# A three-layer interaction network in 9 pairs of tiles instead of 8, the outer two half as wide, with GpSimd's gathers spread between its products

## The chip, the cores and the metric

The kernel runs on one core of a Trainium2 chip. The metric is device time in microseconds (us) of one execution. The engines are named as the profile names them: PE (TensorE, matrix products), DVE (VectorE), ACT (ScalarE), POOL (GpSimd) and SP (SyncE, which only issues transfers here).

## The reference

512 samples each look up one row of 16 numbers in each of 32 tables (`e`: 512 x 32 x 16). Three layers follow; each multiplies every one of the 32 fields with every row of the layer before it, element by element over the 16 numbers, and mixes the products with a weight matrix into 64 rows. The sums over the 16 numbers, with a dense context beside them, go through three small dense layers (the "top").

```python
x0 = xk = embeddings                      # (512, 32, 16)
for W in (W0, W1, W2):                    # 32 x 32 x 64, then 32 x 64 x 64 twice
    xk = relu(einsum('bmd,bhd,mhk->bkd', x0, xk, W))
    outs.append(sum(xk, axis=2))
h = concatenate([outs..., dense_ctx])     # 208
h = max(h @ W_top1 + b_top1, 0); h = max(h @ W_top2 + b_top2, 0)
y = h @ W_top3
```

## The kernel before

The samples are cut into 16 tiles of 32, worked on in 8 pairs; the two tiles of a pair are called t=0 and t=1. A tile has 32 x 16 = 512 columns. A stage is a layer of one pair, written here as (n,p): (0,p) is the first layer of pair p, (1,p) and (2,p) the next two.

**Rows.** POOL gathers the table rows with indirect transfers (`gather`, L281 to L291), 128 rows each, 8 for a tile, so 16 for a pair and 128 in all. When a tile's 8 have landed, SP stores the tile to DRAM twice (`store_x0`, L223). When both tiles of the pair are stored, SP loads them back in three layouts: `h_form` (L233), and `r0_forms` and `r1_forms` (L247, L254), 1 MB a tile each, which hold the 32 fields rotated against each other. SP does this in the order: store t=0, store t=1, h, r0, r1, pair after pair.

**Products.** DVE multiplies a left operand in PSUM (`left`) with four slots of `r0_forms` or `r1_forms` at a time (L493; 2048 columns, a unit is one such product for each tile). PE multiplies each slot with its weights and sums into `result[n]` (L543), the two tiles side by side. POOL makes some of the products of layers 1 and 2 itself (L304, two slots a product, `z_pool`), 4 of 16 slots in (1,p) and 2 in (2,p) for p < 5. ACT turns `result[n]` into `x_sb` with a Relu (L361) and copies operands into `left` (L337, L346).

**Between the stages.** The left operand of layers 1 and 2 comes from `x_sb` of the layer before in two halves: PE copies one with `select` (L577), ACT fetches the other with a transfer (`load_xj1`, L373, into `xj1_forms`). POOL's products of (1,p) wait for this second one, so for the Relu of (0,p).

**Order.** The order on each engine is written out by hand. DVE and PE run (0,0), (1,0), (0,1), (1,1), (0,2), (2,0), (1,2), (0,3), (2,1), (1,3), (0,4), and so on: between (0,p-1) and (0,p) stand (2,p-3) and (1,p-1). POOL gathers 5 tiles (40 gathers) at the start, and then 8 more behind the products of each stage (L315 to L323). By this the last gathers of pair p stand behind the products of (2,p-3) and ahead of those of (1,p-1).

**The top.** The first six pairs go through the three dense layers while PE works on the last two pairs (`early`, 384 columns), the last two pairs at the end (`late`, 128 columns).

Of the kernel before, what the change touches and what calls it, by code (L numbers as in the profile page):

```python
# [14 lines left out]
TB = 32  # L15
C = TB * D
NP = B // (2 * TB)
G = M // 4
# [6 lines left out]
LATE = (NP - EARLY) * 2 * TB  # L25
# [22 lines left out]
HALVES_FIRST = 5  # L48


def pool_chunks(n, p):

    if p < 5:
        return 4 if n == 1 else 2
    return {(1, 5): 4, (2, 5): 6, (1, 6): 4, (2, 6): 6, (1, 7): 4, (2, 7): 4}[n, p]


def form_buffer(n, p):

    return 0 if n == 1 or p == NP - 1 else 1  # L60

# [41 lines left out]

def vector_after(stage):

    return VECTOR_BEFORE[stage] + len(vector_units(*stage))
# [6 lines left out]
def build(nc, table, ids, base, w0, w0_mirror, not_twice, w12, select, dense, w_top1, b_top1, w_top2, b_top2, w_top3,  # L113
          out):
    x0_dram = nc.dram_tensor("x0_rows", (NP, 2, ROWS, C), F32).ap()

    with ExitStack() as ctx:
# [5 lines left out]

        ids_all = sb("ids_all", [128, NP * 2, G], I32)
        table_base = sb("table_base", [128, G], I32)
        row_index = sb("row_index", [128, NP * 2 * G], I32)
        gathered_rows = sb("gathered_rows", [128, GATHERED, G, D])
# [13 lines left out]
        d_sums = sb("d_sums", [128, 3, NP * TB])  # L141
# [14 lines left out]

        top_in = from_spare(2 * 2 * NP * TB).rearrange("p (f t c) -> p f t c", f=2, t=2)
        hidden1 = from_spare(N1 * EARLY * 2 * TB).rearrange("p (k c) -> p k c", k=N1)
        hidden2 = from_spare(N2 * EARLY * 2 * TB).rearrange("p (k c) -> p k c", k=N2)
        late1 = from_spare(N1 * LATE).rearrange("p (k c) -> p k c", k=N1)  # L160
        late2 = from_spare(N2 * LATE).rearrange("p (k c) -> p k c", k=N2)
        y_sb = h_form[0:1, 0]
# [48 lines left out]

        def left_copies(stage, t):

            return 2 * STAGE_AT[stage] + t + 1

        @block.sync
        def _(sp):
            def store_x0(p, t):

                sp.wait_ge(rows_gathered[p][t], 16 * G)  # L220
                for copy in range(2):
                    rows = x0_dram[p, t, M * copy:M * copy + M]
                    sp.dma_start(rows.rearrange("(g m) (b d) -> (m b) g d", m=4, d=D),  # L223
                                 gathered_rows[:, (2 * p + t) % GATHERED]
                                 ).then_inc(x0_stored[p][t], 16)

            def load_h(p, t):
# [5 lines left out]
                sp.dma_start(h_form[:, t], x0_dram[p, t, 0:H].unsqueeze(1).broadcast_to([H, DELTAS, C])  # L233
                             ).then_inc(h_loaded[t], 16)

            def rotated(p, t, q):
                rows = x0_dram[p, t]
                return bass.AP(tensor=rows.tensor, offset=rows.offset + (16 * q + 1) * C,
                               ap=[[C, H], [4 * C, DELTAS], [1, 4 * C]])

            def load_r0(p, t):
# [5 lines left out]
                sp.dma_start(r0_forms[:, p % R0_SLOTS, t].rearrange("p s c -> p (s c)"), rotated(p, t, 0)  # L247
                             ).then_inc(r0_loaded[p % R0_SLOTS][t], 16)

            def load_r1(p, t):  # L250
# [3 lines left out]
                sp.dma_start(r1_forms[:, p % R1_SLOTS, t].rearrange("p s c -> p (s c)"), rotated(p, t, 1)  # L254
# [19 lines left out]
            for k, samples in enumerate((slice(0, EARLY * 2 * TB), slice(EARLY * 2 * TB, B))):  # L274
                sp.wait_ge(y_ready, k + 1)
                sp.dma_start(out[samples].rearrange("b o -> o b"), y_sb[:, samples]).then_inc(y_stored, 16)
# [3 lines left out]
        def _(pool):  # L280
            def gather(half):  # L281
                p, t = divmod(half, 2)
                if half >= GATHERED:
                    before = divmod(half - GATHERED, 2)
                    pool.wait_ge(x0_stored[before[0]][before[1]], 32)
                for g in range(G):
                    at = half * G + g
# [5 lines left out]
            def products(n, p):  # L293
                for k, (q, s0, s1) in enumerate(pool_units(n, p)):
                    forms = (r0_forms[:, p % R0_SLOTS], r1_forms[:, p % R1_SLOTS])[q]
                    unit = POOL_BEFORE[n, p] + k
                    for t in range(2):
# [4 lines left out]
                        if unit >= NZP and t == 0:  # L302
                            pool.wait_ge(z_pool_used, unit - NZP + 1)
                        nc.gpsimd.tensor_tensor(  # L304
                            z_pool[:, unit % NZP, t], forms[:, t, s0:s1],
                            xj1_forms[form_buffer(n, p)][:, t].unsqueeze(1).broadcast_to([128, s1 - s0, C]),
                            ALU.mult
                        ).then_inc(z_pool_ready, 1)

            pool.wait_ge(ids_loaded, 32)  # L310
            nc.gpsimd.tensor_tensor(row_index[:].rearrange("p (k g) -> p k g", g=G), ids_all[:],
                                    table_base[:].unsqueeze(1).broadcast_to([128, NP * 2, G]), ALU.add
                                    ).then_inc(index_ready, 1)
# [12 lines left out]
        def _(act):  # L326
# [6 lines left out]
            def copy_h(p):  # L333
                for t in range(2):
                    act.wait_ge(h_loaded[t], 16 * (p + 1))
                    left_free((0, p), t)
                    nc.scalar.activation(left[:, t, 1], h_form[:, t], ACT.Copy).then_inc(left_copied, 1)  # L337
                    if p > 0:
                        act.wait_ge(z_square_used, p)
                    nc.scalar.activation(z_square[:, t], h_form[:, t], ACT.Square).then_inc(z_square_ready, 1)  # L340

            def copy_xj1(n, p):
                for t in range(2):
                    act.wait_ge(xj1_loaded[form_buffer(n, p)][t], 16 * form_loads(n, p))
                    left_free((n, p), t)
                    nc.scalar.activation(left[:, t, 1], xj1_forms[form_buffer(n, p)][:, t], ACT.Copy  # L346
                                         ).then_inc(left_copied, 1)

            def relu(n, p):
# [11 lines left out]
                nc.scalar.activation(x_sb[n][:], result[n][:], ACT.Relu).then_inc(x_ready[n], 1)  # L361
# [348 lines left out]
```

## Time and profile before

| | |
|---|---|
| median of 3 runs | 379.4 us (375.63 to 386.6) |
| the profiled execution's own time | 375.85 us |
| its span, first to last instruction | 374.0 us, so 1.85 us lie around it |
| PE busy | 301.2 us |
| DVE busy | 270.4 us |
| POOL busy | 258.3 us |
| ACT busy | 59.9 us |

Busy is the time in which an engine runs an instruction, not a wait; the gaps of about 0.3 us between two gathers on POOL do not count. The times below are counted from the first instruction. A timeline row gives start, duration, engine, line, operation, the tile that is written and those that are read; for several like instructions one row, with their count behind an x. In square brackets stands how long the engine was idle before and what ended it. "SPq" and "ACTq" are transfers that SP and ACT issue.

### The profile page before, as it was taken

Reading aid. Unit: us, or ns where it says so; the run is one execution under the profiler, and the core shown is the slowest. Engines: PE = TensorE matmul, PEld = TensorE weight load, DVE = VectorE, ACT = ScalarE, POOL = GpSimd, SP = SyncE. Lnnn points to the kernel's source line nnn. Section 1 sums busy time; section 2 is a strip of 40 time slices with the busy share of each in tenths; the row PEclk is TensorE's granted clock in tenths of the full one; section 3 lists DMA queues with packets and bytes.
Section 4 is the critical chain, followed back from the end, with each engine's and each line's share of the span. In section 5 each row is a group of like instructions: output and inputs, shape, how many; then the busy total and the mean of one; then the engine's idle time right before and its main releaser. Section 6 shows DMA issues by size and latency. Waiting matters only on the chain.

```text
span 374.0 us, 3518 instructions
## 1 busy us (share of the span) xinstructions
PE 301.2 (81%) x1320; PEld 99.2 (27%) x1320; DVE 270.4 (72%) x152; ACT 59.9 (16%) x111; POOL 258.3 (69%) x191
## 2 busy tenths in 40 slices
PE   0000702794999999999999999999999999998996
PEld 0000200231333333232322333233323333332434
DVE  0021002964999989998999999999999799847301
ACT  1011000121111031012201220122032013113012
POOL 5777750971978888797989888897909579809000
PEclk9999965798799999999999999999999999999999
DMA  7358489006924296349438824863590201200000
GB/s 224 61 158 290 113 271 315 1 7 140 416 84 76 22 351 223 69 96 356 148 62 246 338 26 76 326 242 69 151 393 36 56 10 52 56 0 2 0 0 0
DMA packets 50773, 51.99 MB, mean 139 GB/s; under 512 B 37474, under 2 KB 40036, under 8 KB 46532
## 3 DMA queue, kind: packets, MB, share of 16 engines
q1 hardware_dynamic: 40340, 39.92, 32.1%
q10 hardware_dynamic: 6320, 10.79, 10.8%
q0 software_dynamic: 4096, 1.06, 2.6%
q8 instruction: 10, 0.16, 0.2%
q14 instruction: 7, 0.06, 0.0%
HBM read 41.26 MB, written 2.10 MB: 116 GB/s over the span
## 4 chain that ended last, share of the span: by engine, by line
PE 40%; DVE 21%; issue 15%; DMA 7%; another core or an unknown queue 7%; POOL 6%; ACT 2%; SPq 1%; DVEq 0%; ACTq 0%; POOLq 0%
PE result L543 33%; DVE z_vector L493 20%; POOL gathered_rows L288 6%; PE left L577 3%; DMA r_forms<-x_rows 3%; DMA gathered_rows<-table,row_index 2%; DMA xj_forms<-x_sb 1%; DVE d_sums L472 1%; PE result L592 1%; PE y_psum L592 1%; PE result L598 1%; PE y_psum L598 1%; DMA x_rows<-gathered_rows 1%; ACT x_sb L361 1%
## 5 line engine op out<-in xcount | busy, mean ns | idle before, releaser
L493 DVE TENSOR_TENSOR z_vector<-left,r_forms 128x2048 f32<-128x2048 f32 (+1 forms) x122 | 256.1, 2161 | 73.4 <-PE left L577 42.2
L543 PE MATMUL result<-z_vector,w_sb 128*64 128x512 f32 x920 | 210.2, 608 | 52.7 <-issue 38.8
L304 POOL TENSOR_TENSOR z_pool<-r_forms,xj_forms 128x1024 f32<-128x1024 f32 x58 | 136.0, 2379 | 47.0 <-DMA xj_forms<-x_sb 29.5
L288 POOL DMA_INDIRECT gathered_rows<-table,row_index x128 | 121.7, 951 | 37.4 <-issue 36.6
L543 PEld LDWEIGHTS result<-z_vector,w_sb 128*64 128x64 f32 x920 | 66.6, 140 | 191.1 <-issue 171.4
L543 PE MATMUL result<-z_pool,w_sb 128*64 128x512 f32 x232 | 53.3, 599 | 0.0
L361 ACT ACTIVATE x_sb<-result 128x512 f32<-128x512 f32 x24 | 14.4, 598 | 183.8 <-PE result L543 140.7
L577 PE MATMUL left<-x_sb,select_sb 64*128 64x512 f32 x64 | 19.0, 672 | 16.5 <-ACT x_sb L361 16.5
L472 DVE TENSOR_REDUCE d_sums<-x_sb 128x32 f32<-128x512 f32 x24 | 16.1, 678 | 19.7 <-ACT x_sb L361 19.7
L543 PEld LDWEIGHTS result<-z_pool,w_sb 128*64 128x64 f32 x232 | 15.4, 136 | 35.4 <-issue 35.1
L346 ACT ACTIVATE left<-xj_forms 128x512 f32<-128x512 f32 x32 | 18.1, 595 | 17.9 <-DMA xj_forms<-x_sb 11.0
L337 ACT ACTIVATE left<-h_form 128x512 f32<-128x512 f32 x16 | 9.6, 602 | 65.0 <-DVE z_vector L493 39.2
L577 PEld LDWEIGHTS left<-x_sb,select_sb 64*128 64x128 f32 x64 | 5.0, 192 | 29.6 <-issue 28.0
L340 ACT ACTIVATE z_square<-h_form 128x512 f32<-128x512 f32 x16 | 9.8, 613 | 0.0
L543 PE MATMUL result<-z_square,w_sb 128*64 128x512 f32 x32 | 8.2, 592 | 0.0
L499 DVE TENSOR_TENSOR w_sb<-w_sb,w_extra 128x192 f32<-128x192 f32 x1 | 0.4, 358 | 4.5 <-DMA fold_mask<-not_twice 4.5
L377 ACT ACTIVATE r_forms<-d_sums 64x192 f32<-64x192 f32 (+1 forms) x11 | 3.4, 312 | 1.0 <-DVE d_sums L472 0.8
L543 PEld LDWEIGHTS result<-z_square,w_sb 128*64 128x64 f32 x32 | 2.4, 137 | 4.5 <-issue 4.5
L645 PE MATMUL left<-r_forms,w_top_sb 128*128 128x128 f32 (+1 forms) x16 | 2.1, 280 | 1.7 <-ACT r_forms L377 1.7
L592 PE MATMUL y_psum<-r_forms,w_top_sb 128*128 128x384 f32 (+1 forms) x8 | 3.1, 512 | 0.0
L592 PE MATMUL result<-r_forms,w_top_sb 128*128 128x384 f32 (+1 forms) x8 | 3.1, 512 | 0.0
L598 PE MATMUL y_psum<-r_forms,w_top_sb 128*128 128x384 f32 x8 | 2.8, 499 | 0.0
(32 smaller groups left out, 26.0 us busy)
## 6 DMA issues: line engine op xcount, KB each, us to landing
r_forms<-x_rows SPq DMA_DIRECT2D x32, 1024.0 KB, 10.2
xj_forms<-x_sb ACTq DMA_DIRECT2D x32, 256.0 KB
h_form<-x_rows SPq DMA_DIRECT2D x16, 256.0 KB
gathered_rows<-table,row_index POOLq DMA_INDIRECT x128
x_rows<-gathered_rows SPq DMA_DIRECT2D x32, 64.0 KB, 2.5
w_sb<-w ACTq DMA_DIRECT2D x1, 1024.0 KB, 5.4
w_top_sb<-w_top ACTq DMA_DIRECT2D x1, 512.0 KB
w_top_sb<-w_top ACTq DMA_DIRECT2D x1, 256.0 KB
```

Source lines behind the costliest of these rows:

```text
L288: nc.gpsimd.indirect_dma_start(gathered_rows[:, half % GATHERED, g], None, table, bass.IndirectOffsetOnAxis(ap=row_index[:, at:at + 1], ax ...
L304: nc.gpsimd.tensor_tensor(z_pool[:, unit % NZP, t], forms[:, t, s0:s1], xj1_forms[form_buffer(n, p)][:, t].unsqueeze(1).broadcast_to([128, ...
L337: nc.scalar.activation(left[:, t, 1], h_form[:, t], ACT.Copy).then_inc(left_copied, 1)
L340: nc.scalar.activation(z_square[:, t], h_form[:, t], ACT.Square).then_inc(z_square_ready, 1)
L346: nc.scalar.activation(left[:, t, 1], xj1_forms[form_buffer(n, p)][:, t], ACT.Copy).then_inc(left_copied, 1)
L361: nc.scalar.activation(x_sb[n][:], result[n][:], ACT.Relu).then_inc(x_ready[n], 1)
L472: nc.vector.tensor_reduce(d_sums[:, n, p * TB:p * TB + TB], x_sb[n][:].rearrange("p (b d) -> p b d", d=D), AXIS.X, ALU.add).then_inc(x_sum ...
L493: nc.vector.tensor_tensor(z_vector[:, unit % NV, t, 0:s1 - s0], left[:, t, bank].unsqueeze(1).broadcast_to([128, s1 - s0, C]), forms[:, t, ...
L543: done = nc.tensor.matmul(result[n][K * t:K * t + K], weights, z[:, t], start=first, stop=last)
L577: done = nc.tensor.matmul(left[:, t, 0], select_sb[K * t:K * t + K], x_sb[n - 1][K * t:K * t + K], start=True, stop=True)
L592: done = nc.tensor.matmul(bank[:, 0:EARLY * 2 * TB], w_top1_sb[0:rows, half, 128 * k:128 * k + 128], top_in[0:rows, half, :, 0:EARLY * TB] ...
L598: done = nc.tensor.matmul(bank[:, 0:EARLY * 2 * TB], w_top2_sb[:, n, 128 * (k - N1):128 * (k - N1) + 128], hidden1[:, n], start=n == 0, st ...
```

## The change

Pairs are no longer all alike. `SAMPLES` gives 16 samples a tile to the first and the last pair and 32 to the seven between, so there are 9 pairs. A tile of 16 samples has 256 columns, 4 gathers, 0.5 MB of `r0_forms`, and all its products, matrix products and copies are half as wide. The first 7 pairs are now the early ones (416 columns), the last two the late ones (96).

POOL's share of the products changes a little: none in (1,0), 2 slots in (1,1), 4 in (2,5) and (2,8), 6 in (2,6) and (2,7), else as before. The gathers get another order:

- 24 gathers at the start, which are those of pairs 0 and 1 (half a pair and a whole one);
- 16 more, those of pair 2, in fours: the first four once PE has signalled the first `select`, each further four after one more unit of DVE's products has been consumed by PE;
- the other 88 in groups of two or three, one behind each of POOL's own products from (1,1) on.

```diff
+SAMPLES = [16] + [32] * 7 + [16]
+NP = len(SAMPLES)
+GATHERS = [M * _n // 128 for _n in SAMPLES for _t in range(2)]
-HALVES_FIRST = 5
+GATHERS_FIRST = 40
 def pool_chunks(n, p):
-    if p < 5:
-        return 4 if n == 1 else 2
-    return {(1, 5): 4, (2, 5): 6, (1, 6): 4, (2, 6): 6, (1, 7): 4, (2, 7): 4}[n, p]
+    few = {(1, 0): 0, (1, 1): 2, (2, 5): 4, (2, 6): 6, (2, 7): 6, (2, 8): 4}
+    return few.get((n, p), 4 if n == 1 else 2)
+def gathers_behind(products):
+    return GATHERS_FIRST + 8 * (products - 1) // 3, GATHERS_FIRST + 8 * products // 3
...
                         nc.gpsimd.tensor_tensor(
-                            z_pool[:, unit % NZP, t], forms[:, t, s0:s1],
+                            z_pool[:, unit % NZP, t, :, 0:columns(p)], r_form(q, p, t)[:, s0:s1],
...
+                        behind = gathers_behind(POOL_BEFORE[n, p] * 2 + 2 * k + t + 1)
+                        gather(behind[0], behind[1])
...
-            for half in range(HALVES_FIRST):
-                gather(half)
-            half = HALVES_FIRST
+            gather(0, 24)
+            pool.wait_ge(selected, 1)
+            for k in range(4):
+                gather(24 + 4 * k, 28 + 4 * k)
+                pool.wait_ge(z_vector_used, k + 2)
             for n, p in STAGES:
-                if n > 0:
-                    products(n, p)
-                    if half < 2 * NP:
-                        gather(half)
-                        half += 1
+                products(n, p)
```

The other edits follow from the widths: slices `0:columns(p)`, a packed view of `r0_forms` and `r1_forms` (`r_form`), `START[p]` in place of `TB * p`, a `table_base` of 128 columns instead of 8, and `y_sb` by tile and sample.

POOL's order at the start of the program, before. `x0_stored_p0_t0` is the store of pair 0's tile t=0; gathers write `gathered_rows`, products `z_pool`.

```order
L288 DMA gathered_rows<-table,row_index 128x16 [waits index_ready]
L288 DMA gathered_rows<-table,row_index 128x16 x31
L288 DMA gathered_rows<-table,row_index 128x16 [waits x0_stored_p0_t0]
L288 DMA gathered_rows<-table,row_index 128x16 x7
L304 TENSOR_TENSOR z_pool<-r_forms,xj_forms 128x1024 [waits xj1_loaded0_t0,r0_loaded_0_t0,r1_loaded_0_t0]
L304 TENSOR_TENSOR z_pool<-r_forms,xj_forms 128x1024 [waits xj1_loaded0_t1,r0_loaded_0_t1,r1_loaded_0_t1]
L304 TENSOR_TENSOR z_pool<-r_forms,xj_forms 128x1024 x2
```

POOL's order at the same place now.

```order
L311 DMA gathered_rows<-table,row_index 128x16 [waits index_ready]
L311 DMA gathered_rows<-table,row_index 128x16 x23
L311 DMA gathered_rows<-table,row_index 128x16 [waits x0_stored_p0_t0,selected]
L311 DMA gathered_rows<-table,row_index 128x16 x3
L311 DMA gathered_rows<-table,row_index 128x16 [waits z_vector_used]
L311 DMA gathered_rows<-table,row_index 128x16 x3
L311 DMA gathered_rows<-table,row_index 128x16 [waits x0_stored_p0_t1,z_vector_used]
L311 DMA gathered_rows<-table,row_index 128x16 x3
L311 DMA gathered_rows<-table,row_index 128x16 [waits z_vector_used]
L311 DMA gathered_rows<-table,row_index 128x16 x3
L326 TENSOR_TENSOR z_pool<-r_forms,xj_forms 128x1024 [waits r0_loaded_1_t0,xj1_loaded0_t0,r1_loaded_1_t0,z_vector_used]
```

The unbroken run of 40 gathers is one of 24; four fours follow that wait for PE, and the first product is now that of (1,1).

POOL's order in the middle of the program, around the gathers of pair 4 (tile t=1, the gathers from `waits x0_stored_p2_t1` on), before: two products of (2,1), eight gathers, four products of (1,3).

```order
L304 TENSOR_TENSOR z_pool<-r_forms,xj_forms 128x1024 [waits xj1_loaded1_t0,z_pool_used,r0_loaded_1_t0,r1_loaded_1_t0]
L304 TENSOR_TENSOR z_pool<-r_forms,xj_forms 128x1024 [waits xj1_loaded1_t1,r0_loaded_1_t1,r1_loaded_1_t1]
L288 DMA gathered_rows<-table,row_index 128x16 [waits x0_stored_p2_t1]
L288 DMA gathered_rows<-table,row_index 128x16 x7
L304 TENSOR_TENSOR z_pool<-r_forms,xj_forms 128x1024 [waits xj1_loaded0_t0,z_pool_used,r0_loaded_0_t0,r1_loaded_0_t0]
L304 TENSOR_TENSOR z_pool<-r_forms,xj_forms 128x1024 [waits xj1_loaded0_t1,r0_loaded_0_t1,r1_loaded_0_t1]
L304 TENSOR_TENSOR z_pool<-r_forms,xj_forms 128x1024 [waits z_pool_used]
```

The same tile's gathers now, with the same products around them.

```order
L326 TENSOR_TENSOR z_pool<-r_forms,xj_forms 128x1024 [waits xj1_loaded1_t0,z_pool_used,r0_loaded_1_t0,r1_loaded_1_t0]
L311 DMA gathered_rows<-table,row_index 128x16 x3
L326 TENSOR_TENSOR z_pool<-r_forms,xj_forms 128x1024 [waits xj1_loaded1_t1,r0_loaded_1_t1,r1_loaded_1_t1]
L311 DMA gathered_rows<-table,row_index 128x16 [waits x0_stored_p2_t1]
L311 DMA gathered_rows<-table,row_index 128x16
L326 TENSOR_TENSOR z_pool<-r_forms,xj_forms 128x1024 [waits xj1_loaded0_t0,z_pool_used,r0_loaded_0_t0,r1_loaded_0_t0]
L311 DMA gathered_rows<-table,row_index 128x16 x3
L326 TENSOR_TENSOR z_pool<-r_forms,xj_forms 128x1024 [waits xj1_loaded0_t1,r0_loaded_0_t1,r1_loaded_0_t1]
L311 DMA gathered_rows<-table,row_index 128x16 x3
L326 TENSOR_TENSOR z_pool<-r_forms,xj_forms 128x1024 [waits z_pool_used]
```

Six of the tile's eight gathers have moved behind the first two products of (1,3), which wait for `xj1_loaded0`. So it is for every pair from 3 to 7.

## Rows read from the trace of the kernel before

**Rows 1.** The page: busy tenths of PE and POOL in 40 slices of the span.
```profile
PE   0000702794999999999999999999999999998996
...
POOL 5777750971978888797989888897909579809000
```

**Rows 2.** Windows: start:end, length, busy (instructions) by engine, granted clock, DMA.
```profile
91.00:97.60 6.60, 4.06 (x10) 1.24 (x12) 6.60 (x4) 1.20 (x2) 4.74 (x3) 0.50 0.97 346
175.00:275.00 100.00, 98.07 (x446) 30.91 (x442) 99.28 (x54) 17.00 (x31) 84.09 (x62) 1.00 0.60 183
```

**Rows 3.** Timeline of the start: gathers 8, 24 and 40, pair 0's products.
```profile
12.54 0.94 POOL L288 DMA_INDIRECT gathered_rows<-table,row_index  x1 [0.30 <-issue]
...
25.39 2.29 DVE L493 TENSOR_TENSOR z_vector<-left,r_forms 128x2048 f32<-128x2048 f32 x1 [20.33 <-DMA r_forms<-x_rows]
...
32.55 0.95 POOL L288 DMA_INDIRECT gathered_rows<-table,row_index  x1 [0.31 <-issue]
...
52.56 0.94 POOL L288 DMA_INDIRECT gathered_rows<-table,row_index  x1 [0.30 <-issue]
...
60.07 0.60 ACT L361 ACTIVATE x_sb<-result 128x512 f32<-128x512 f32 x1 [26.95 <-remote]
```

**Rows 4.** Timeline of PE from 36 us.
```profile
38.07 6.06 PE L543 MATMUL result<-z_vector,w_sb 128*64 128x512 f32 x16 [38.07 <-issue]
43.95 1.04 PE L543 MATMUL result<-z_square,w_sb 128*64 128x512 f32 x4
...
93.54 6.92 PE L543 MATMUL result<-z_vector,w_sb 128*64 128x512 f32 x22 [4.59 <-DVE z_vector L493]
```

**Rows 5.** Timeline of DVE, pairs 0 to 2.
```profile
62.93 8.88 DVE L493 TENSOR_TENSOR z_vector<-left,r_forms 128x2048 f32<-128x2048 f32 x4 [25.00 <-PE left L577]
...
72.33 8.87 DVE L493 TENSOR_TENSOR z_vector<-left,r_forms 128x2048 f32<-128x2048 f32 x4
89.00 8.88 DVE L493 TENSOR_TENSOR z_vector<-left,r_forms 128x2048 f32<-128x2048 f32 x4 [7.80 <-PE left L577]
...
98.98 17.67 DVE L493 TENSOR_TENSOR z_vector<-left,r_forms 128x2048 f32<-128x2048 f32 x8
```

**Rows 6.** Timeline of the Relu of (0,1) and POOL's first product of (1,1).
```profile
87.17 0.60 ACT L361 ACTIVATE x_sb<-result 128x512 f32<-128x512 f32 x1 [3.69 <-PE result L543]
...
92.86 9.33 POOL L304 TENSOR_TENSOR z_pool<-r_forms,xj_forms 128x1024 f32<-128x1024 f32 x4 [7.99 <-DMA xj_forms<-x_sb]
```

**Rows 7.** Timeline of POOL: last gather of pair 4; two products, gather behind.
```profile
159.71 0.95 POOL L288 DMA_INDIRECT gathered_rows<-table,row_index  x1 [0.30 <-issue]
...
213.90 4.71 POOL L304 TENSOR_TENSOR z_pool<-r_forms,xj_forms 128x1024 f32<-128x1024 f32 x2
218.77 0.98 POOL L288 DMA_INDIRECT gathered_rows<-table,row_index  x1 [0.16 <-issue]
```

**Rows 8.** Timeline of DVE: ends of (0,3), (0,4), (0,7); a two-slot unit.
```profile
141.68 2.29 DVE L493 TENSOR_TENSOR z_vector<-left,r_forms 128x2048 f32<-128x2048 f32 x1 [0.41 <-issue]
...
177.98 2.29 DVE L493 TENSOR_TENSOR z_vector<-left,r_forms 128x2048 f32<-128x2048 f32 x1 [0.71 <-issue]
...
275.82 8.88 DVE L493 TENSOR_TENSOR z_vector<-left,r_forms 128x2048 f32<-128x2048 f32 x4
...
294.59 2.35 DVE L493 TENSOR_TENSOR z_vector<-left,r_forms 128x1024 f32<-128x1024 f32 x2
```

**Rows 9.** Timeline of ACT: the Relus of (0,4) and (0,7); last gather of pair 3 on POOL.
```profile
125.78 0.94 POOL L288 DMA_INDIRECT gathered_rows<-table,row_index  x1 [0.30 <-issue]
...
185.53 0.60 ACT L361 ACTIVATE x_sb<-result 128x512 f32<-128x512 f32 x1 [2.21 <-PE result L543]
...
291.44 0.60 ACT L361 ACTIVATE x_sb<-result 128x512 f32<-128x512 f32 x1 [2.69 <-PE result L543]
```

**Rows 10.** The chain that ended last: start, length, engine and line.
```profile
103.67 18.18 PE result L543 x84
```

**Rows 11.** Timeline of PE: the first matmuls of the top's late part.
```profile
367.22 2.05 PE L645 MATMUL left<-r_forms,w_top_sb 128*128 128x128 f32 x16 [1.71 <-ACT r_forms L377]
```

More of the change, by code:

```diff
@@ L14 @@
 B, M, D, K = 512, 32, 16, 64
[L15 to L18, printed above, removed]
+SAMPLES = [16] + [32] * 7 + [16]
+NP = len(SAMPLES)
+START = [sum(SAMPLES[:_p]) for _p in range(NP + 1)]
+C = max(SAMPLES) * D
+GATHERS = [M * _n // 128 for _n in SAMPLES for _t in range(2)]
+GATHERS_BEFORE = [sum(GATHERS[:_k]) for _k in range(2 * NP + 1)]
 ROWS = 2 * M
@@ L24 @@
 EARLY = NP - 2
-LATE = (NP - EARLY) * 2 * TB
+EARLY_COLUMNS, LATE = 2 * START[EARLY], 2 * (START[NP] - START[EARLY])
 NV = 3
@@ L280, in _, with gather @@
         def _(pool):
[L281 to L287, printed above, removed]
+            rows = [(half, g) for half in range(2 * NP) for g in range(GATHERS[half])]
+            def gather(first, end):
+                for half, g in rows[first:end]:
+                    p, t = divmod(half, 2)
+                    if half >= GATHERED and g == 0:
+                        before = divmod(half - GATHERED, 2)
+                        pool.wait_ge(x0_stored[before[0]][before[1]], 32)
+                    at = GATHERS_BEFORE[half] + g
                     nc.gpsimd.indirect_dma_start(
@@ L539, in _, with side_by_side @@
         def _(pe):
-            def side_by_side(n, weights, z, first, last):
+            def side_by_side(n, p, weights, z, first, last):
                 for t in range(2):
-                    done = nc.tensor.matmul(result[n][K * t:K * t + K], weights, z[:, t], start=first, stop=last)
+                    done = nc.tensor.matmul(result[n][K * t:K * t + K, 0:columns(p)], weights, z[:, t, 0:columns(p)],
+                                            start=first, stop=last)
                 return done
@@ L576, in select @@
                 for t in range(2):
-                    done = nc.tensor.matmul(left[:, t, 0], select_sb[K * t:K * t + K],
-                                            x_sb[n - 1][K * t:K * t + K], start=True, stop=True)
+                    done = nc.tensor.matmul(left[:, t, 0, 0:columns(p)], select_sb[K * t:K * t + K],
+                                            x_sb[n - 1][K * t:K * t + K, 0:columns(p)], start=True, stop=True)
                 done.then_inc(selected, 1)
@@ L673 @@
     starts = np.cumsum([0] + [t.shape[0] for t in tables[:-1]]).astype(np.int32)
-    base = np.repeat(starts.reshape(G, 4).T, TB, axis=0)
-    ids = a["ids"].reshape(NP, 2, TB, G, 4).transpose(4, 2, 0, 1, 3).reshape(128, NP * 2, G)
+    ids, base = [], []
+    for p in range(NP):
+        for t in range(2):
+            first, gathers = B // 2 * t + START[p], GATHERS[2 * p + t]
+            rows = a["ids"][first:first + SAMPLES[p]].T.reshape(gathers, 128)
+            ids.append(rows.T)
+            base.append(np.repeat(starts, SAMPLES[p]).reshape(gathers, 128).T)
+    ids, base = np.concatenate(ids, axis=1), np.concatenate(base, axis=1)
     h, d = np.arange(128) // DELTAS, np.arange(128) % DELTAS
```

129 lines of the change are left out of this document (69 added, 60 removed).

## The prediction

> **What bounds the kernel now.** I read the page's slices first, then the windows, then the timelines of each engine, and the chain of waits last, to see which wait ends last in each stage. In the slices PE works in hardly more than one of the first seven (65 us) and is full from the eleventh to the end; POOL is busy without a break from the eleventh to the 29th [rows 1]. So the span has three parts.
>
> The start: a pair needs 16 gathers before it can begin, and a gather costs POOL 1.25 us (16 of them lie between 32.55 and 52.56) [rows 3]. Pair 0's tile t=0 is multiplied at 25.39 and PE is through with (0,0) at 44.99, yet the Relu that waits only for PE's signal begins at 60.07 [rows 3, 4]. That is 15.1 us after PE, and 6.6 us after POOL's last gather of the first run, which ended at 53.50. DVE and PE stand still until 62.93 [rows 5].
>
> The middle: from 175 to 275 us DVE works 99.28 of 100, PE 98.07 and POOL 84.09 without the gaps between its gathers [rows 2]. I write E(p) for the end of DVE's second product of (0,p). E(3) is 143.97 and E(7) 284.70, so a pair takes 140.73 / 4 = 35.2 us [rows 8]. The three engines are nearly even, and none has much slack.
>
> The tail: from E(7) = 284.70 to the end at 374.0, 89.3 us, PE works through what is left.
>
> **The change, step by step.** *Start.* Pair 0 now needs 8 gathers. Its tile t=1 ends with gather 8, as t=0 did before, so its product can begin where t=0's began, at 25.4; its rows are half as long, which may save up to 2 us more. I take 25. A half-wide product costs what a two-slot unit costs today, 2.35 / 2 = 1.2 us [rows 8], so DVE is done at 26.2. PE's 20 matmuls took 6.92 us [rows 4]; at half the columns that is 3.5, or up to 4.6 if all run at the lower clock. I take 4.5: 30.7. The late signal is not explained by any row; I only see that the Relu came 6.6 us after the run of gathers. The run now ends with gather 24 at 33.5 [rows 3]. Bounds: prompt, 30.8; as late as before behind PE, 45.8; as late as before behind the gathers, 40.1. I take 38.5, nearest to the last. From Relu to DVE's first product of (1,0) it was 2.86 us [rows 3, 5], of which a half-wide select saves 1: DVE starts at 40.4 instead of 62.93.
>
> (1,0) is now all DVE's: 8 half products and a sum, 9.8 us; (0,1) 4.5. E(1) is 54.7 instead of 81.20 [rows 5]. From there to (1,1) it is 7.8 us as before [rows 5], 62.5. (1,1) took 14.4 us (to the end of the first two of the products that begin at 98.98) and gets two slots more (2.35) [rows 5, 8], less 0.3 for a shorter sum: 78.9. With (0,2) E(2) is 83.4. Before it was 107.8 (half of the eight products that begin at 98.98) [rows 5]. The start gains 24.4 us. POOL's fours of gathers end at 40.4 + 4 x 5.0 and some 0.7 of waits, 61; the rows of pair 2 need 17.2 to 19.6 us from there (worked out below), 78 to 81, so they are hidden, with 2 to 5 us to spare. Behind those waits stand only these gathers and POOL's products of (1,1), which wait for a later Relu anyway.
>
> *Middle.* Here the change puts a wait in the path. Of each later tile t=1, six gathers now stand behind POOL's first two products of (1,p-1), and these wait for the Relu of (0,p-1). So pair p's rows hang on pair p-1's first layer, and (0,p) on DVE hangs on pair p's rows: a loop that has to go round once a pair. Its length, from E(p-1) to E(p):
>
> - E to Relu: DVE ends (0,4) at 180.27, the Relu begins at 185.53: 5.3 [rows 8, 9]. PE had no backlog there.
> - Relu to POOL's product, through the transfer of `xj_forms`: 87.17 to 92.86, 5.7; POOL had waited 7.99 us for it [rows 6].
> - POOL's two products 4.71, and behind each 0.16 and three gathers (two steps of 1.25, and 0.97): 12.0 [rows 3, 7].
> - Last gather's end to E: pair 3's ends at 126.72, E(3) is 143.97, so 17.2; pair 4's 160.66 to 180.27, 19.6 [rows 7 to 9]. In both DVE waited for the rows, so this is what landing, storing, loading and two products take. I take 17.2, since gathers in small groups press less on the transfers.
>
> Sum 40.2, with the other end 42.5. DVE needs 35.2 a pair, so DVE waits 5 us in front of each (0,p), and PE with it. Before, these gathers stood ahead of the same products and hung on no Relu of (0,p-1), so the loop was not closed. POOL itself has time: between its last gather of one pair and the products of (1,p-1) lie four products and ten gathers, 22 us of the 40. The loop holds from E(2) to E(7), five times: 201. The waits of PE's signals behind long runs of gathers go away, but in the middle no Relu but that of (0,p-1) is on the path, and its 5.3 has none in it. E(7) is 83.4 + 201 = 284.4, where before it was 284.7: the whole gain of the start is given back.
>
> *Tail.* Pair 8's gathers stand behind products 31 to 33, of (1,6) and (2,5); they are issued well ahead. What is left behind E(7) is as before, and half a pair more: 156 matmuls a pair (20 in the first layer, 64 in each other, 8 for select) at 18.18 / 84 = 0.2164 us [rows 10], halved, 16.9. No row shows a matmul of 256 columns. The nearest narrow one is 128 columns wide and takes 2.05 / 16 = 0.128 us [rows 11]; midway on the line from there to 0.2164 a half-wide one would take some 0.157 instead of 0.108, 7.7 us more for the half pair. I take the half, because those narrow ones do not run side by side in twos as a pair's tiles do, and keep the 7.7 for the range. PE had 1.5 us of backlog at E(7) before (Relu of (0,7) 6.74 behind it instead of 5.3) [rows 8, 9], and has none now. The top's early part grows by 8% in columns and its late part shrinks by a quarter; I count them even. 89.3 + 16.9 - 1.5 = 104.7.
>
> The span is 284.4 + 104.7 = 389.1, and with the 1.85 around it 391.0, against 375.85 in the profiled execution of before (4% more) and 379.4 in the median (3%).
>
> Counted at nothing: the wider `table_base` (its load lies beside that of `ids`), the ninth pair's additional Relus and copies (ACT is busy 16%), and its additional transfers (smaller ones, in the tail, where the slices of PE are full without them). Without that cover it would be a few tenths each.
>
> **The clock.** Where PE had stood still for 4.59 us ahead of 93.54, the clock in 91.0 to 97.6 was 0.50, so 1.2 GHz; from 97.6 on, with no such gap, 1.00 [rows 2, 4]. In the loop PE would stand still for some 5 to 6 us ahead of each (0,p). If the 20 matmuls of (0,p) run at 1.2 GHz, each turn grows by up to 20 x 0.2164 = 4.3 us. The Trainium skill (TensorE: Matmul & The Clock Gate, "HAM oscillation — how this bites in real kernels") tells of a kernel that waits for a transfer in every turn of its loop and starts every turn at the lower clock. By that rule each of the five turns would pay; the trace agrees in the one place just named.
>
> **Rivals.**
> - *The rows come in time* (the other side). If the loop is under 35.2, DVE stays full and the start's gain is kept: 83.4 + 5 x 35.2 + 104.7 = 364.1, so 366. It decides when the four terms are 5 us shorter. For it: 17.2 was taken beside long runs of gathers, and 5.7 beside a burst of loads. Against it: none of the four has a shorter row, and POOL's 12.0 is pure work. 2 in 10.
> - *Half of it*: loop of 37 to 38, 373 to 379, no change that can be told. 1.3 in 10.
> - *The clock falls in each turn*: up to 5 x 4.3 more, 401 to 412. 1.7 in 10.
> - *The signals stay late at the start*, 15 us behind PE although fewer gathers run: 45.8 instead of 38.5, so 7 us more, 398; without the start's gain at all, 400 and over. 0.7 in 10. That signals come at once would be 8 less, 383.
>
> **How the numbers follow.** The forecast, the loop at 38 to 42.5 with the start between its bounds, holds 380 to 400: 4.3 in 10. I predict 391. With the rivals, 367 to 405 leaves out about 1 in 10 at each end. A measurement of this kernel tells about 2% from no change, so 372 to 387 counts as the same: faster 0.2; same 0.25 (half of the loop, and the lower end of the forecast); slower 0.55.
>
> **What would show it.** In the profile after: the first Relu near 38 to 40, select and (1,0) 20 us earlier; E(2) near 83; then on DVE an idle time of 5 us and more in front of every (0,p) from p = 3 to 7, ended by `r_forms`, the first of them longest (some 11 us, because (0,3) alone also pays for the start being ahead); on POOL an idle time ended by `xj_forms` in front of each first product of (1,p); E(7) near 284; PE's clock at 1.2 GHz behind some of the gaps. The prediction is wrong if DVE is full from (1,1) to (0,7), or if the rows of pair p land before DVE ends (1,p-1); then the last gather or the loads were quicker than the rows show, and the time is near 366.

## The result and the profile after

| | before | after |
|---|---|---|
| median of 10 runs each, us | 377.66 (375.63 to 386.6) | 399.48 (394.17 to 404.38) |
| ratio, after to before | | 1.054, 95% interval 1.049 to 1.060 |
| profiled execution, its span, us | 375.85, 374.0 | 400.76, 398.2 |
| E(2), end of DVE's second product of (0,2) | 107.9 | 86.3 |
| E(2) to E(7) | 176.8 | 205.2 |
| tail, E(7) to the end of the span | 89.3 | 106.6 |

The changed kernel is slower by 5.4%. The profiled execution of after was one of its slower ones, 1.3 us above the median. Of its span 21.5 us went away at the start, 28.4 came in the middle and 17.3 in the tail: 24.2 more.

The page of after: busy tenths of PE and DVE in 40 slices, and two of the costliest groups (line, operation, count, busy, mean ns, idle time before and what ended most of it).

```profile
PE   0032573999866999399959997899979999999896
...
DVE  0020764999909995699949993999499997696201
...
L516 DVE TENSOR_TENSOR z_vector<-left,r_forms 128x2048 f32<-128x2048 f32 (+1 forms) x140 | 261.4, 1924 | 89.7 <-DMA r_forms<-x_rows 57.0
...
L326 POOL TENSOR_TENSOR z_pool<-r_forms,xj_forms 128x1024 f32<-128x1024 f32 (+1 forms) x60 | 130.6, 2191 | 74.1 <-DMA xj_forms<-x_sb 60.1
```

PE was full from the eleventh slice on in [rows 1], and DVE in the window of [rows 2]; now DVE drops once a pair, in about every fourth slice, first to nothing and then to 3 to 6 tenths, and PE drops in the same slice or the next. DVE stood idle 57.0 us until rotated forms (`r_forms`) came (37.9 of them between E(2) and E(7), the rest at the start), POOL 60.1 us until the other operand (`xj_forms`) came. DVE's timeline in the middle shows where (the bracket is the idle time before, and what ended it).

```profile
204.14 2.29 DVE L516 TENSOR_TENSOR z_vector<-left,r_forms 128x2048 f32<-128x2048 f32 x1 [5.90 <-DMA r_forms<-x_rows]
206.77 2.29 DVE L516 TENSOR_TENSOR z_vector<-left,r_forms 128x2048 f32<-128x2048 f32 x1 [0.34 <-DMA r_forms<-x_rows]
...
245.63 2.29 DVE L516 TENSOR_TENSOR z_vector<-left,r_forms 128x2048 f32<-128x2048 f32 x1 [6.15 <-DMA r_forms<-x_rows]
...
286.63 2.29 DVE L516 TENSOR_TENSOR z_vector<-left,r_forms 128x2048 f32<-128x2048 f32 x1 [5.63 <-DMA r_forms<-x_rows]
```

These are the first products of (0,5), (0,6) and (0,7); ahead of (0,3) and (0,4) it waited 10.29 and 8.29. From E(4) to E(7) a pair took (284.70 - 180.27) / 3 = 34.8 us in [rows 8]; now it takes (291.56 - 167.82) / 3 = 41.2. One turn of what holds it, in the chain of work that ended last (start, length, what):

```profile
206.77 2.30 DVE z_vector L516
...
209.12 6.23 PE result L566 x20
...
215.37 0.61 ACT x_sb L384
...
216.00 3.77 DMA xj_forms<-x_sb
...
219.99 1.45 POOL z_pool L326
...
226.02 2.38 POOL z_pool L326
...
231.10 3.98 DMA gathered_rows<-table,row_index
...
239.49 8.79 DMA r_forms<-x_rows
...
248.29 2.30 DVE z_vector L516
```

DVE's last product of (0,5), PE's sums of it, the Relu, the transfer for layer 1, POOL's first two products of (1,5) with three gathers behind each, the landing of the last gather, the load of pair 6's rotated forms, DVE's last product of (0,6). It ends where it began, one pair on.

The start in after, from the timeline: PE's last four records for (0,0), POOL's last gather of the run of 24, the first Relu, ACT's copy of tile t=1's `xj_forms` for (1,0), and the Relus of (1,0) and (0,1).

```profile
30.02 1.10 PE L566 MATMUL result<-z_square,w_sb 128*64 128x256 f32 x4
...
32.74 0.95 POOL L311 DMA_INDIRECT gathered_rows<-table,row_index  x1 [0.31 <-issue]
...
37.98 0.38 ACT L384 ACTIVATE x_sb<-result 128x256 f32<-128x256 f32 x1 [14.71 <-remote]
...
47.65 0.39 ACT L368 ACTIVATE left<-xj_forms 128x256 f32<-128x256 f32 x1 [3.20 <-DMA xj_forms<-x_sb]
...
63.39 0.87 ACT L384 ACTIVATE x_sb<-result 128x256 f32<-128x256 f32 x2 [10.59 <-remote]
```

### The profile page after: what moved, and what is told of

Read it like the earlier page. It is cut to its first block, busy times and chain, and to the rows that moved or that the text cites. A ratio compares the mean times of both kernels' runs of the same rounds, so it can differ in the third digit from the quotient of the medians.

```text
span 398.2 us, 3914 instructions
## 1 busy us (share of the span) xinstructions
PE 316.3 (79%) x1476; PEld 112.5 (28%) x1476; DVE 275.8 (69%) x173; ACT 62.2 (16%) x122; POOL 253.8 (64%) x193
## 4 chain that ended last, share of the span: by engine, by line
PE 35%; DMA 22%; POOL 13%; issue 12%; another core or an unknown queue 6%; DVE 5%; ACT 2%; SPq 2%; ACTq 0%; POOLq 0%; DVEq 0%
PE result L566 29%; DMA r_forms<-x_rows 9%; POOL gathered_rows L311 8%; DMA xj_forms<-x_sb 6%; POOL z_pool L326 5%; DMA gathered_rows<-table,row_index 5%; DVE z_vector L516 5%; DMA x_rows<-gathered_rows 2%; PE left L601 2%; ACT x_sb L384 1%; SPq L242 1%; PE result L616 1%; PE y_psum L616 1%; PE result L622 1%
## 5 line engine op out<-in xcount | busy, mean ns | idle before, releaser
L566 PE MATMUL result<-z_vector,w_sb 128*64 128x512 f32 (+1 forms) x1056 | 225.1, 578 | 65.1 <-DVE z_vector L516 34.6
L326 POOL TENSOR_TENSOR z_pool<-r_forms,xj_forms 128x1024 f32<-128x1024 f32 (+1 forms) x60 | 130.6, 2191 | 74.1 <-DMA xj_forms<-x_sb 60.1
L566 PEld LDWEIGHTS result<-z_vector,w_sb 128*64 128x64 f32 x1056 | 78.4, 145 | 208.0 <-issue 150.4
L566 PE MATMUL result<-z_pool,w_sb 128*64 128x512 f32 (+1 forms) x240 | 52.7, 577 | 3.7 <-POOL z_pool L326 3.7
L384 ACT ACTIVATE x_sb<-result 128x512 f32<-128x512 f32 (+1 forms) x27 | 14.8, 550 | 184.3 <-PE result L566 144.9
L496 DVE TENSOR_REDUCE d_sums<-x_sb 128x32 f32<-128x512 f32 (+1 forms) x27 | 16.6, 617 | 22.0 <-ACT x_sb L384 22.0
L601 PE MATMUL left<-x_sb,select_sb 64*128 64x512 f32 (+1 forms) x72 | 19.1, 609 | 9.5 <-ACT x_sb L384 9.5
L368 ACT ACTIVATE left<-xj_forms 128x512 f32<-128x512 f32 (+1 forms) x36 | 19.0, 549 | 37.1 <-DVE z_vector L516 18.1
L359 ACT ACTIVATE left<-h_form 128x512 f32<-128x512 f32 (+1 forms) x18 | 10.0, 554 | 70.9 <-DMA h_form<-x_rows 54.7
L362 ACT ACTIVATE z_square<-h_form 128x512 f32<-128x512 f32 (+1 forms) x18 | 10.2, 566 | 0.0
```

Source lines behind the costliest of these rows:

```text
L326: nc.gpsimd.tensor_tensor(z_pool[:, unit % NZP, t, :, 0:columns(p)], r_form(q, p, t)[:, s0:s1], xj1_forms[form_buffer(n, p)][:, t, 0:colum ...
L359: nc.scalar.activation(left[:, t, 1, 0:columns(p)], h_rows, ACT.Copy).then_inc(left_copied, 1)
L362: nc.scalar.activation(z_square[:, t, 0:columns(p)], h_rows, ACT.Square).then_inc(z_square_ready, 1)
L368: nc.scalar.activation(left[:, t, 1, 0:columns(p)], xj1_forms[form_buffer(n, p)][:, t, 0:columns(p)], ACT.Copy).then_inc(left_copied, 1)
L384: nc.scalar.activation(x_sb[n][:, 0:columns(p)], result[n][:, 0:columns(p)], ACT.Relu).then_inc(x_ready[n], 1)
L496: nc.vector.tensor_reduce(d_sums[:, n, START[p]:START[p + 1]], x_sb[n][:, 0:columns(p)].rearrange("p (b d) -> p b d", d=D), AXIS.X, ALU.ad ...
```

## Experiments

E(p) is worked out from DVE's timeline of each run, in us; the tail is the span less E(7). Eleven kernels ran, in four groups; the median of the kernel before beside them was 377.7, 378.1, 379.9 and 380.5.

| run | E(1) | E(2) | E(3) | E(4) | E(5) | E(6) | E(7) | tail | median |
|---|---|---|---|---|---|---|---|---|---|
| before | 81.2 | 107.9 | 144.0 | 180.3 | 215.1 | 249.9 | 284.7 | 89.3 | 377.7 |
| after | 56.0 | 86.3 | 124.6 | 167.8 | 209.1 | 250.6 | 291.6 | 106.6 | 399.5 |
| `ahead1` | 56.8 | 86.3 | 118.7 | 157.3 | 192.1 | 228.4 | 263.6 | 106.7 | 371.9 |
| `ahead2` | 54.9 | 86.0 | 119.1 | 158.6 | 193.5 | 228.3 | 263.1 | 107.1 | 372.7 |
| `old_cut_closed` | 81.9 | 122.3 | 163.8 | 205.9 | 247.0 | 288.0 | 328.3 | 88.8 | 418.7 |
| `old_cut_open` | 81.6 | 113.7 | 160.5 | 195.3 | 230.1 | 264.9 | 299.7 | 89.3 | 390.0 |
| `grouped` | 55.0 | 87.0 | 116.6 | 151.1 | 185.9 | 220.7 | 255.5 | 107.1 | 364.6 |
| `grouped40` | 74.3 | 101.6 | 134.2 | 168.7 | 203.5 | 238.4 | 273.2 | 107.1 | 382.1 |
| `dummies8` | 57.5 | 86.2 | 127.4 | 167.5 | 207.5 | 247.3 | 287.0 | 110.1 | 399.7 |
| `dummies5` | 56.7 | 86.1 | 123.2 | 164.7 | 204.4 | 244.5 | 284.2 | 106.6 | 393.4 |

### Opening the loop: `ahead2` and `ahead1`

The theory is that pair p's last gathers stand behind the products that wait for pair p-1's Relu. Moving each group of gathers earlier by one or two products changes no amount of work.

```diff
 def gathers_behind(products):
-    return GATHERS_FIRST + 8 * (products - 1) // 3, GATHERS_FIRST + 8 * products // 3
+    ahead = 2
+    behind = [GATHERS_FIRST + 8 * (j + ahead) // 3 if j else GATHERS_FIRST for j in (products - 1, products)]
+    return behind[0], behind[1]
```

With two, pair p's last gather is ahead of (1,p-1)'s products; `ahead1` is the same with `ahead = 1`, and three gathers stay behind the first of them.

> The changed kernel with one edit: each group of gathers stands two of POOL's products earlier, so that the last gather of pair p comes behind (2,p-3) and ahead of both products of (1,p-1), as before the change; cut, waits at the start and number of groups are those of the change. Theory (the loop through POOL's products of (1,p-1) sets the time of the middle): without its 12.1 us on POOL the loop is 29 us, shorter than DVE's 35.2 us a pair; E(2) stays near 86, E(3) near 114, E(7) near 255, and with a tail of 106.6 the time is 360 to 370 us. Rival (the half-wide pairs or the splitting of the gathers cost the time): the time stays within 1% of the changed kernel's 399 us.

> The changed kernel with the gathers one product earlier: three gathers of pair p instead of six stand behind products of (1,p-1), all behind the first one. Theory: the loop loses one product and three gathers, 6.1 us of 41.0, and is 34.9 us, as long as DVE's own 35.2 us; DVE waits 0 to 2 us in front of (0,p), time 362 to 374 us, nearly that of two products earlier. Rival (waits add up with the place of the gathers, no threshold): half way, 380 to 384 us.

Measured: 372.7 us (ratio to before 0.988, 0.983 to 0.993) and 371.9 (0.987, 0.981 to 0.992). From E(4) on a pair takes 34.8 us in `ahead2`, as in [rows 8], and 35.4 in `ahead1`. With half of the gathers still behind the Relu the loop was just short enough: below DVE's own time it costs next to nothing, and above it all of the difference. That is a threshold; half of the way gave all of the gain. The window from E(5) to E(7) of `ahead2` (busy of PE, PE's weight loads, DVE, ACT and POOL, then the clock):

```profile
193.45:263.07 69.62, 68.80 (x314) 21.92 (x312) 69.62 (x39) 12.44 (x22) 59.34 (x44) 1.00 0.58 178
```

DVE is busy for all of 69.62 us. `ahead2` was 3 us slower than the range I gave: from E(2) to E(4) it took 72.7 us, where `grouped` (below) takes 64.1. Its waits from 80 to 142 us name the place (waited for, us in total, times, longest):

```profile
PE result L568 <- POOL z_pool L328: 8.1, 2, 4.4
```

A run of eight gathers had come between POOL's two products of (1,1) (68.7 and 80.9), PE waited 4.4 us for the second, DVE for PE; the other wait of PE, 3.7, was for a product of (1,2), between the gathers in twos and threes. Gathers between products cost where PE is waiting for POOL, as at the start, and nothing where POOL runs ahead.

### Closing the loop in the old cut: `old_cut_closed` and `old_cut_open`

The kernel before, with its 8 pairs of 32 samples (the old cut of the samples into pairs) and its gathers spread behind the products.

```diff
                         ).then_inc(z_pool_ready, 1)
+                        j = POOL_BEFORE[n, p] * 2 + 2 * k + t + 1
+                        gather(HALVES_FIRST * G + 8 * max(0, j - 1 - 3) // 3, HALVES_FIRST * G + 8 * max(0, j - 3) // 3)
...
-                    if half < 2 * NP:
-                        gather(half)
-                        half += 1
```

`old_cut_open` has 1 in place of each 3 of `- 3`.

> The kernel before, eight pairs of 32 samples and its run of 40 gathers at the start, with only its later gathers spread in twos and threes so that six gathers of each tile t=1 stand behind the first two products of (1,p-1). Theory: the same loop of some 41 us holds from E(2) = 108 to E(7), so E(7) is near 313, and with a tail of 89 us the time is 398 to 408 us, slower than before by 5 to 8%. Rival (the cut costs the time): within 2% of the kernel before, 374 to 384 us.

> The kernel before with its later gathers spread in twos and threes, but the last gather of pair p still ahead of the products of (1,p-1). Theory: spreading by itself costs nothing, the middle stays at DVE's 35.2 us a pair: 372 to 380 us, no change that can be told. Rival (the splitting itself costs): 385 us and over.

Measured: 418.7 us (ratio 1.108, 1.103 to 1.114) and 390.0 (1.033, 1.028 to 1.037), both slower than expected. The loop itself came out as in after: six turns of 40.2 to 42.1 us closed, 34.8 open from E(3) on. DVE's first products of (0,5) and (0,6) when closed:

```profile
242.12 2.29 DVE L490 TENSOR_TENSOR z_vector<-left,r_forms 128x2048 f32<-128x2048 f32 x1 [5.78 <-DMA r_forms<-x_rows]
...
283.10 2.29 DVE L490 TENSOR_TENSOR z_vector<-left,r_forms 128x2048 f32<-128x2048 f32 x1 [5.69 <-DMA r_forms<-x_rows]
```

So the loop needs neither the new cut nor the new start. I had missed that here pair 2 is in it too (one turn more). The open kernel's 390.0 us is in the range of its rival, that the splitting costs; but the cost lies at the start alone, where spread gathers stretch POOL's products of (1,0) and (1,1) while PE waits for them, 3.2 and 9.0 us: E(2) 113.7 against 107.9, E(3) 160.5 against 144.0. The longer of the two waits:

```profile
121.39 3.68 PE L540 MATMUL result<-z_pool,w_sb 128*64 128x512 f32 x8 [9.04 <-POOL z_pool L304]
```

### The cut without the spreading: `grouped`

```diff
-                        behind = gathers_behind(POOL_BEFORE[n, p] * 2 + 2 * k + t + 1)
-                        gather(behind[0], behind[1])
...
+            issued = GATHERS_FIRST
             for n, p in STAGES:
                 products(n, p)
+                if pool_units(n, p):
+                    gather(issued, issued + 8)
+                    issued += 8
```

> The new cut and the new start stay; GpSimd's gathers stand eight in a row behind all products of a stage, as in the kernel before (behind (1,1): 40 to 47, behind (2,0): 48 to 55, and so on), so pair p's last gather stands ahead of (1,p-1)'s products. Theory (what the change lost is the spreading alone, which put six of pair p's gathers behind (1,p-1)'s first two products and so closed a loop): no loop, about 34.8 us a pair on VectorE from E(2) = 86 on, E(7) 261 to 266, tail 106.7, so 369 to 374 us. Rival (rows of eight bring TensorE's late signals back, and these cost time in the middle): 1 to 4 us in each of five turns, 376 to 392 us.

Measured: 364.6 us (363.6 to 365.1), ratio to before 0.964 (0.958 to 0.969): 8.7% under after and 3.6% under before, the best of all. What DVE waited for between E(2) and E(7) in before, in after and here (one row of each kernel's waits):

```profile
DVE z_vector L493 <- DMA r_forms<-x_rows: 1.6, 2, 1.0
```

```profile
DVE z_vector L516 <- DMA r_forms<-x_rows: 37.9, 10, 10.3
```

```profile
DVE z_vector L518 <- remote: 2.7, 1, 2.7
```

The spreading alone makes the whole loss: 34.9 us lie between `grouped` and after. Of these `ahead2` wins 26.8 back by the place of the gathers alone. Rows of eight gathers cost little in the middle: one wait of 2.7 us in the turn from E(2) to E(3), 2.2 us behind a row of eight, and none in the four turns after it; the rival is out. It is some 5 us faster than I expected, since from E(2) to E(3) there stands the half-wide (2,0): that turn is 29.6, and I had counted a whole pair.

### The cut without the new start: `grouped40`

```diff
-            gather(0, 24)
-            pool.wait_ge(selected, 1)
-            for k in range(4):
-                gather(24 + 4 * k, 28 + 4 * k)
-                pool.wait_ge(z_vector_used, k + 2)
+            gather(0, 40)
```

> The run grouped (new cut, eights behind all products of a stage) with the start of the kernel before: gathers 0 to 39 in one row. It tells the cut from the start. Theory (the new start is worth the whole gain of that run; the new cut alone is worth nothing, as its tail is 17 us longer and the first Relu still waits for the end of the first row): E(1) 74, E(2) 101 to 103, then 34.8 a pair, E(7) 275 to 278, tail 106.7: 382 to 388 us, against 364.6 with the new start. Rival (the cut itself gains, by less work ahead of the first product and behind the last): 365 to 375 us.

Measured: 382.1 us, ratio 1.014 (1.002 to 1.025). The narrow outer pairs, with POOL's changed share of the products, gain nothing by themselves: with them E(2) is 6.3 us earlier than before and E(2) to E(7) 5.2 shorter, but the tail is 17.8 longer. The 17.5 us between the medians of this and `grouped` belong to the shorter first run of gathers.

### TensorE's late signals: `first40` and `first8`

Both are the changed kernel with another start: 40 gathers in one row as above, or

```diff
-            gather(0, 24)
+            gather(0, 8)
             pool.wait_ge(selected, 1)
-            for k in range(4):
-                gather(24 + 4 * k, 28 + 4 * k)
-                pool.wait_ge(z_vector_used, k + 2)
+            gather(8, 40)
```

> The changed kernel with gathers 0 to 39 issued in one row at the start, without the waits for VectorE's and TensorE's signals. Theory of the signals (TensorE's signal is seen only when the row of gathers ends): the row ends near 55 us, so the first Relu starts at 54 to 62 us (38.0 in the changed kernel) although TensorE's matmuls still end near 31. Rival (the signal is late by a fixed 7 us or for the traffic of the start): Relu at 36 to 40.

> The changed kernel with only gathers 0 to 7 at the start; 8 to 39 follow in one row when the first select matmuls have signalled. Theory of the signals (late only while a row of gathers runs): nothing is gathered while TensorE works on (0,0), so the first Relu starts within 1.5 us of its matmuls' end, near 32 us; the next pair's rows come some 20 us later, E(1) near 72 to 78, so slower than the changed kernel by 5 to 15 us. Rival (late for another reason): Relu still near 38.

One run each: 414.1 and 417.4 us. `first40`: PE's last records for (0,0), the last gather of the row, the Relu that waits for PE alone.

```profile
31.64 1.10 PE L561 MATMUL result<-z_square,w_sb 128*64 128x256 f32 x4
...
52.60 0.94 POOL L311 DMA_INDIRECT gathered_rows<-table,row_index  x1 [0.30 <-issue]
...
57.41 0.38 ACT L379 ACTIVATE x_sb<-result 128x256 f32<-128x256 f32 x1 [32.51 <-issue]
```

`first8`: the same Relu with no gather running; then the last record of (1,0) on PE, ACT's last work ahead of the Relu of (1,0), DVE's first product of (0,1), the last gather of the row of 32 (32.31 to 71.94), and the Relu of (1,0).

```profile
30.01 0.76 PE L563 MATMUL result<-z_square,w_sb 128*64 128x256 f32 x4
30.81 0.38 ACT L381 ACTIVATE x_sb<-result 128x256 f32<-128x256 f32 x1 [7.58 <-PE result L563]
...
45.06 0.38 PE L563 MATMUL result<-z_vector,w_sb 128*64 128x256 f32 x1 [0.28 <-issue]
...
60.51 0.61 ACT L359 ACTIVATE z_square<-h_form 128x512 f32<-128x512 f32 x1
...
63.35 2.29 DVE L513 TENSOR_TENSOR z_vector<-left,r_forms 128x2048 f32<-128x2048 f32 x1 [21.81 <-DMA r_forms<-x_rows]
...
71.00 0.94 POOL L311 DMA_INDIRECT gathered_rows<-table,row_index  x1 [0.30 <-issue]
...
77.62 0.38 ACT L381 ACTIVATE x_sb<-result 128x256 f32<-128x256 f32 x1 [16.50 <-remote]
```

With the row to 53.5 the first Relu came 24.7 us behind PE; with no row, at once; and the Relu of (1,0), under a row to 71.9, 32.2 us behind PE. Of these 32.2 only the last 16.5 are the signal's alone: until 61.1 ACT was held by pair 1's `h_form`, which stands ahead of this Relu in its order. The lateness follows the end of the row, as expected, and not a fixed time. The size of the rest was missed: `first8` lost 17.9 us against after, not 5 to 15. Of them 12.6 stand at E(1) (68.5 against 56.0), where DVE had waited 21.8 us for pair 1's rows, and 4.3 more came between E(1) and E(2), in the stage with the late signal.

### The clock on the loop: `dummies`, `dummies8`, `dummies5`

Behind its waits in the loop PE's granted clock is 0.62 to 0.76 over the next 7 us (windows behind E(3) to E(7) of after). Spare matmuls, whose result is not used, fill the wait.

```diff
             for p in range(NP - 1):
                 layer(1, p, {1: [lambda: select(2, p - 1)]} if p > 0 else {})
+                for k in range(8 if 2 <= p <= 6 else 0):
+                    nc.tensor.matmul(y_psum[K * (k % 2):K * (k % 2) + K], w12_sb[:, 0, 0, 0], w12_sb[:, 0, 1],
+                                     start=True, stop=True)
```

This is `dummies5`; `dummies8` does it for every p > 0, and `dummies` has 17, all into `y_psum[0:K]`, for every p > 0.

> The changed kernel with 17 spare matmuls of 512 columns (about 3.8 us) on TensorE ahead of the products of each (0,p) from p = 2, into a bank that is not read before it is written anew; their result is not used. They fill the wait in which the clock falls. Theory: in the changed kernel 16 matmuls behind E(p) take 5.35 us where 16 at the full clock take 3.60, so the clock is worth 1.3 to 1.7 us in each of six turns, on the closed loop: 389 to 393 us, granted clock near 1.00 in the 7 us behind E(p) (0.76 without). Rival (the clock's part lies beside other work, since GpSimd's product waits for the form's load and not for TensorE's end): 398 to 401 us. Should the spare matmuls stand in the way of (0,p)'s own, slower than 401.

> The changed kernel with 8 spare matmuls of 512 columns ahead of the products of each (0,p) from p = 2, alternately into the two halves of the same bank, as the kernel's own pairs stand; their result is not used. The run with 17 in one half showed those at 0.86 us each (34 records of 0.43 us), 14.6 us in all, which was longer than the wait; eight in pairs should take 3.6 us (16 records of 0.225). Theory (the lowered clock behind E(p) lengthens the loop: 16 records in 5.35 us instead of 3.60): 1.3 to 1.7 us in each of six turns, 389 to 393 us, granted clock 0.9 to 1.0 in the 7 us behind E(p) (0.76 without). Rival (the clock's part is not on the loop, or the clock is as low with the spares): 397 to 401 us.

> The run dummies8 with its 8 spare matmuls only ahead of (0,3) to (0,7), where VectorE waits for the rotated forms, and none ahead of (0,2) and (0,8), where it doesn't. Theory (the lowered clock lengthens the closed loop by 1.3 to 1.7 us a turn; dummies8 gained this and gave it back where the spares stood in the way: first layer's Relu 8.2 us behind E(2) instead of 4.6, and 11.3 behind E(8) instead of 7.9): E(3) 124.5, four turns of 39.7 to 40.1, E(7) 283.5 to 285.5, tail 106.7, 392 to 394 us. Rival (the spares gain nothing that lasts): 398 to 401 us.

`dummies` failed by its own size: 468.2 us. Its spares on PE, 29 records of one stretch:

```profile
235.66 12.61 PE L653 MATMUL y_psum<-w_sb 128*64 128x512 f32 x29
```

A matmul shows as two records, and these took 0.43 us each, twice the 0.2164 of [rows 10]: the kernel's own stand in pairs, one for each tile in its own half of the bank, and the spares of `dummies5`, put in such pairs, took 3.60 us for 16 records (0.225). Seventeen in one half took some 14.6 us, longer than the wait.

`dummies8` gave 399.7 us (ratio 1.060, 1.048 to 1.073): no change in the total. Its turns in the loop did get shorter (40.1, 40.0, 39.8, 39.7 from E(3) to E(7), against 43.3, 41.2, 41.5, 41.0), but ahead of (0,2) and (0,8), where PE does not wait, the spares stood in the way (E(2) to E(3) 41.1 against 38.2, tail 110.1 against 106.6). `dummies5` leaves these out: 393.4 us, as expected, and 6.0 under after by the medians. The intervals of their ratios to before overlap (1.045, 1.030 to 1.060, and 1.054, 1.049 to 1.060), so the gain in the total is not shown beyond doubt; that of the turns is seen in the profiles: from E(3) to E(7) 161.0 us instead of 167.0. PE's timeline behind E(6), in after and in `dummies5`:

```profile
250.64 5.35 PE L566 MATMUL result<-z_vector,w_sb 128*64 128x512 f32 x16 [4.36 <-DVE z_vector L516]
```

```profile
244.86 3.60 PE L566 MATMUL result<-z_vector,w_sb 128*64 128x512 f32 x16
```

and the windows of 7 us behind E(5), in after and in `dummies5` (columns as in the window of `ahead2`):

```profile
209.00:216.00 7.00, 6.88 (x24) 2.16 (x26) 7.00 (x5) 1.20 (x2) 3.43 (x3) 0.76 0.45 103
```

```profile
204.40:211.40 7.00, 7.00 (x36) 2.32 (x34) 7.00 (x4) 1.20 (x2) 2.87 (x3) 1.00 0.42 110
```

Behind its wait PE takes 5.35 us for 16 records, at a granted clock of 0.76 on the mean of the stretch (part at 1.2, part at 2.4 GHz); without a wait 3.60 at 1.00. That is 1.75 us a turn on PE, some 1.5 on the loop.

## Why the prediction was right, and where it was off

The forecast was slower, at 391.0 us within 367 to 405; the time is 399.5. The mechanism was right: the loop, where it closes, and that it gives back the start's whole gain (E(7) came at 291.6, against 284.7 before). `ahead1` and `ahead2` opened it, `old_cut_closed` made it without the rest of the change, and `grouped` has the rest without it. The rows did not come in time, nor was it half of that; the first signal came as forecast, neither prompt nor 15 us late. One rival was half true: the clock did fall in each turn, at a third of the price.

The span was put at 389.1 and came to 398.2. The 9.1 us between lie in these terms:

- **The start, E(2) 86.3 instead of 83.4.** The first steps held within 1 us: DVE done with (0,0) at 26.4 (26.2), PE at 31.1 (30.7), Relu 37.98 (38.5), DVE 39.8 (40.4). Then two delays that I had not counted. (1,0) took 11.8 us instead of 9.8: DVE waited 2.2 us for ACT's copy at 47.65, and this for the transfer of `xj_forms`. And the Relus of (1,0) and (0,1) came late, at 63.4, 2.5 us behind gathers that I had called fours that wait for PE: their waits were met by then, and twelve ran in one row.
- **The loop, 41.0 instead of 40.2 on the mean of five turns**, 4.2 us in all. The first turn took 38.2, since PE had not waited ahead of (0,2), and its Relu came 4.6 us behind E(2); the four others took 41.0 to 43.3. In the turn shown: E to Relu 6.3 (5.3); to POOL's product 4.6 (5.7); the two products and six gathers 12.06 (12.0); last gather's end to E 18.5 (17.2). The second and the fourth are off by about as much in opposite directions; that they cancel is luck. The first is the clock: `dummies5` brought it, on the mean of E(3) to E(7), from 6.4 to 5.2, and its last three turns to 39.7 to 40.1. So the sum was that of a loop at the full clock, and I had made the fallen clock a rival of 401 to 412 us at 4.3 us a turn, instead of a term. It fell in every turn from E(3) on: the windows of 7 us behind E(3) to E(7) have 0.62 to 0.76. But it cost about 1.5 us a turn, since only part of the 20 records runs at 1.2 GHz. The Trainium skill (TensorE: Matmul & The Clock Gate, "HAM oscillation — how this bites in real kernels") tells of a loop that pays in every turn for its wait; the trace agrees on that.
- **The tail, 106.6 instead of 104.7.** A half-wide record (two of them are a matmul; the prediction counts records) takes 1.95 / 16 = 0.122 us (PE's 16 from 49.35 in after), not 0.108: 156 of them are 2.1 us more, which is as much as is missing. No run takes the tail's other terms apart, but the clock behind E(7) is not what is missing: in `dummies5` it is at 1.00 there, and the tail is the same. The 0.157 that I kept for the range was too much.

What the wait in front of (0,p) would be ended by, its place, that the first is the longest (10.3 us, some 11 forecast), and POOL's idle time ended by `xj_forms` all came as written. That the gathers in twos and threes would free PE's signals in the middle was also right, and worth little: in `grouped`, with rows of eight, DVE waited so once, for 2.7 us.

## What to carry to other kernels

Before a piece of work is moved behind an instruction that waits, write down what that wait hangs on and follow it until it leaves the pair or comes back to the piece moved: if it comes back once a turn, the turn is as long as the sum of its parts, and it costs nothing until that sum passes the busiest engine's own time. Being off the bottleneck engine is no protection: POOL was busy 253.8 of 398.2 us. And part a change before keeping or dropping it: here the start was worth some 17.5 us, the cut about nothing (`grouped40`: 0.2 to 2.5% slower than before), the spreading minus 35.

## What was not expected of the hardware

- While POOL issues a long unbroken row of indirect gathers, what waits for PE's signal alone starts only 1.6 to 6.6 us after the end of the row's last gather (first Relus of before, after, `first40` and `grouped40`, Relu of (1,0) in `first8`): 24.7 us behind PE's last matmul in `first40`, 6.9 in after, after an idle time of 16.5 in `first8`, and at once without a row. What holds it is not shown: DVE's and ACT's signals came through in the same stretches, and some of PE's own (in `first8` DVE began (0,1), which waits for three of them, at 63.35, inside the row). With groups of two or three between POOL's products none was late: from E(2) to E(7) each of after's Relus begins within 0.2 us of PE's end.
- Spare work to hold up the clock pays only where the engine waits for certain: eight spare matmuls (3.60 us) ahead of (0,3) to (0,7) brought E(2) to E(7) from 205.2 to 198.1 us in `dummies5`; in `dummies8`, with two more places where PE did not wait, the whole span is but 1.1 us under after's.
